# Third layer of a graph network: shifted between-tile work, two pairs a turn, a diagonal matrix as weight

**Profile.** How to read it: one execution, slowest core, us unless ns; L and a number is a source line. 1 busy time by engine, 2 the same in 40 slices (tenths; PEclk the granted TensorE clock), 3 DMA queues, 4 the chain that set the end, 5 groups by cost and what they waited for, 6 DMA issues and landing times. The chain is left out here.

```text
span 2769.1 us, 37444 instructions
## 1 busy us (share of the span) xinstructions
PE 1899.7 (69%) x7536; PEld 1314.3 (47%) x7536; DVE 1409.2 (51%) x2383; ACT 604.3 (22%) x1125; POOL 1194.4 (43%) x1315
## 2 busy tenths in 40 slices
PE   4000004977577688589975788888888888699997
PEld 3000003655355466355544555555555555366664
DVE  7678898755455523012226676566666566101111
ACT  0500000211121121001114544444444433100000
POOL 4374787777777200400017654455444444300010
PEclk9999999988788888699985676677678878689998
DMA  5887602744355420899934322222222212297885
GB/s 218 312 335 300 233 1 82 204 143 143 119 166 171 131 68 19 266 316 303 321 103 145 95 67 63 69 72 66 62 59 67 59 53 63 69 310 246 260 267 173
DMA packets 311819, 430.53 MB, mean 155 GB/s; under 512 B 32921, under 2 KB 284005, under 8 KB 304978
## 3 DMA queue, kind: packets, MB, share of 16 engines
q1 hardware_dynamic: 265618, 346.00, 37.9%
q0 software_dynamic: 46144, 83.84, 10.6%
HBM read 332.81 MB, written 97.01 MB: 155 GB/s over the span
## 5 line engine op out<-in xcount | busy, mean ns | idle before, releaser
L194 POOL DMA_INDIRECT big_a<-p_dram,pna_stage x464 | 441.5, 952 | 438.2 <-DVE banks L1424 324.7
L197 POOL DMA_INDIRECT dense<-dense_stage x456 | 476.2, 1044 | 165.7 <-issue 140.3
L612 PE MATMUL banks<-turned_w,xg 128*128 128x320 f32 x1000 | 312.4, 458 | 130.2 <-DVEq L771 118.0
L1524 PE MATMUL banks<-ident,m 128*128 128x128 f32 x904 | 215.9, 384 | 151.8 <-ACT m L1468 151.8
L600 PE MATMUL banks<-ident,wt 128*128 128x128 f32 x625 | 108.2, 314 | 299.6 <-DMA wt<-dense 297.8
L1599 PE MATMUL banks<-wt,big_b 128*128 128x320 f32 x1000 | 285.8, 446 | 23.7 <-DMA big_b<-x_dram 20.2
L612 PEld LDWEIGHTS banks<-turned_w,xg 128*128 128x128 f32 x1000 | 190.8, 203 | 213.8 <-issue 163.1
L1468 ACT ACTIVATE m<-z,pna_ok 128x256 f32 x452 | 204.9, 500 | 369.5 <-PE banks L1524 281.0
L783 DVE TENSOR_TENSOR big_b<-big_b,banks 128x640 f32<-128x640 f32 x250 | 205.3, 821 | 134.7 <-PE banks L612 97.5
L600 PEld LDWEIGHTS banks<-ident,wt 128*128 128x128 f32 x625 | 97.6, 207 | 325.6 <-issue 312.9
L1524 PEld LDWEIGHTS banks<-ident,m 128*128 128x128 f32 x904 | 141.0, 193 | 228.0 <-issue 228.0
(11 more groups left out here) (262 smaller groups left out, 2490.4 us busy)
## 6 DMA issues: line engine op xcount, KB each, us to landing
wt<-dense SPq DMA_DIRECT2D x375, 640.0 KB, 5.6
dense<-zeros SPq DMA_DIRECT2D x50, 1600.0 KB, 6.0
big_a<-p_dram,pna_stage POOLq DMA_INDIRECT x464, 2.7
dense<-dense_stage POOLq DMA_INDIRECT x456
big_b<-in_xT SPq DMA_DIRECT2D x1, 3200.0 KB, 11.7
big_c<-in_x SPq DMA_DIRECT2D x1, 3200.0 KB, 14.9
x_dram<-x1g SPq DMA_DIRECT2D x5, 640.0 KB, 3.3
big_b<-x_dram POOLq DMA_DIRECT2D x5, 640.0 KB, 8.8
```

The lines of the kernel that those rows point to most:

```text
L194: return nc.gpsimd.indirect_dma_start(to, None, table, IndirectOffsetOnAxis(ap=index, axis=0))
L197: return nc.gpsimd.indirect_dma_start(table, IndirectOffsetOnAxis(ap=index, axis=0), rows, None, **how)
L612: last = nc.tensor.matmul(banks[:, 4 + 2 * h + half, 0:HGT], xg[:, h * P:(h + 1) * P], turned_w[:, q, half * HGT:(half + 1) * HGT], start= ...
L1524: last = nc.tensor.matmul(bank[:, (2 * part + c) * P:(2 * part + c + 1) * P], data[:, u, c * P:(c + 1) * P], ident[:, :], start=False, sto ...
```

**Starting point.**

| | before |
|---|---|
| median time | 2757.09 us |
| the profiled execution's own time | 2770.81 us |
| its span | 2769.1 us |
| PE / DVE / ACT / POOL busy, share of the span | 69 / 51 / 22 / 43 % |
| stage of the third layer, 1454 to 2420 us | 966 us |
| busy in that stage, PE / DVE / ACT / POOL | 771 / 598 / 395 / 483 us |
| squares in that stage (one for each pair) | 226, mean 631 ns |
| z, max, min in that stage (one of each for each pair) | 226 each; mean 680, 689, 690 ns |
| VectorE's wait for ScalarE's square of the mean, 1600 to 2300 us | 200.1 us in 19 waits |
| ScalarE's wait for TensorE's use of m, same stretch | 221.4 us in 141 waits |

**Reference program.**

```python
m = relu(concat([h[src], h[dst]]) @ pre_W + pre_b)      # one row for each edge
s, q = segment_sum(m, dst), segment_sum(m * m, dst)
mean = s / deg;  std = sqrt(relu(q / deg - mean * mean) + EPS)
mx, mn = segment_max(m, dst), segment_min(m, dst)       # 0 where a node has no edge
agg = concat([mean, mx, mn, std])
h_t = relu(concat([h, agg, agg * amp, agg * att]) @ post_W + post_b)
x = layernorm(h + relu(h_t @ mix_W + mix_b))
```

**Change tried.** A turn of the loop now takes two pairs (a quad of slots); a tile's pairs are rounded up to whole quads. m and the square have two buffers of one pair each, and m is one activation of 512 columns. Slots that are not there hold the node's first edge again and are no longer set to zero; instead the first slot of a tile is multiplied by a diagonal matrix with degree + 1 - 4 x quads on its diagonal, and all others by the identity. So the products that transpose and add are plain float32 matmuls, without `is_transpose`. The square of the mean moves from ScalarE to VectorE, the residual part from two TensorE matmuls to VectorE's first step of ht, the turning of the extremes to the end of the turn before, and the last layer norm step one tile later; y, mv, rstd, dev and sq_mean get two buffers, and the turn counts of all tiles are loaded into registers ahead of the first.

```diff
+                s(nc.vector.scalar_tensor_tensor(weight[:, :], banks[:, 4, 0:NT], -4.0, deg_rank[:, :], ALU.mult, ALU.add))
...
+                    s(nc.vector.tensor_tensor(mean_sq[:, :], mean, mean, ALU.mult))
...
-                    s(nc.vector.tensor_copy(ht[:, :], banks[:, 6, 0:D]))
+                    s(nc.vector.tensor_tensor(ht[:, :], banks[:, 6, 0:D], big_d[:, t * D:(t + 1) * D], ALU.add))
...
+                        nc.vector.tensor_scalar(mats[:, 1 + t % MATS, :], ident[:, :], weight[:, t:t + 1], None, ALU.mult
+                                                ).then_inc(mats_ready, 1)
...
-                            for u in range(2):
-                                nc.scalar.activation(m[:, u, :], z[:, ds(at, 1), u * D:(u + 1) * D].rearrange("p o d -> p (o d)"),
-                                                     ACT.Relu, scale=pna_ok[:, ds(ok_at * 2 + u, 1)]).then_inc(m_ready, 1)
-                            nc.scalar.activation(sq[:, :, :], m[:, :, :], ACT.Square).then_inc(sq_ready, 1)
+                            for h in range(2):
+                                nc.scalar.activation(m[:, h, :], z[:, ds(at, 1), :].rearrange("p o d -> p (o d)"), ACT.Relu
+                                                     ).then_inc(m_ready, 1)
+                            for h in range(2):
+                                nc.scalar.activation(sq[:, h, :], m[:, h, :], ACT.Square).then_inc(sq_ready, 1)
...
-                        with pe.Fori(0, count):
-                                for u in range(2):
-                                    for c in range(2):
-                                        last = nc.tensor.matmul(bank[:, (2 * part + c) * P:(2 * part + c + 1) * P],
-                                                                data[:, u, c * P:(c + 1) * P], ident[:, :],
-                                                                start=False, stop=False, is_transpose=True)
+                        with pe.Fori(0, counts[t]):
+                                for h in range(2):
+                                    for c in range(4):
+                                        last = nc.tensor.matmul(bank[:, (2 * part + c % 2) * P:(2 * part + c % 2 + 1) * P],
+                                                                data[:, h, c * P:(c + 1) * P],
+                                                                mat if h == 0 and c < 2 else ident[:, :], start=False, stop=False)
...
-                        nc.tensor.matmul(banks[:, 6, 0:D], ident[:, :], big_d[:, (t - 1) * D:t * D], start=False, stop=False)
...
+                    if t < NT:
+                        pe.wait_ge(ends_ready, t + 1)
+                        for c in range(4):
+                            last = nc.tensor.transpose(turned5[:, c * P:(c + 1) * P],
+                                                       extremes[:, t % 2, c // 2, (c % 2) * P:(c % 2 + 1) * P], ident[:, :])
```

More of the change, by code:

```diff
@@ L211, in build @@
         kcol = psb("kcol", [NT, 1])
[L212 removed]
+        plan_f = psb("plan_f", [1, 7, NT])
         plan_i = psb("plan_i", [1, 2, NT], I32)
@@ L640, in _ @@
                 s = Steps(dve, plan_step)
-                kf, pairs_f, upto, tmp_f, flag = (plan_f[:, f, :] for f in range(5))
+                kf, pairs_f, upto, tmp_f, flag, quads_f, upto_q = (plan_f[:, f, :] for f in range(7))
                 ki, tmp_i = plan_i[:, 0, :], plan_i[:, 1, :]
@@ L689, in _ @@
                 dve.sem_inc(plan_ready, 1)
+                s(nc.vector.tensor_copy(ki, pairs_f))
                 s(nc.vector.tensor_copy(tmp_f, windows))
-                s(nc.vector.tensor_scalar(tmp_i[:, 0:1], upto[:, NT - 1:NT], 7.0, None, ALU.add))
-                s(nc.vector.tensor_scalar(pairs_f, pairs_f, flag[:, 2:3], None, ALU.mult))
                 s.settle()
-                s(nc.vector.tensor_scalar(tmp_f, tmp_f, flag[:, 1:2], float(WINDOW // 2), ALU.mult, ALU.mult))
-                s(nc.vector.tensor_scalar(tmp_i[:, 0:1], tmp_i[:, 0:1], 3, None, ALU.arith_shift_right))
+                s(nc.vector.tensor_scalar(ki, ki, 1, None, ALU.add))
+                s(nc.vector.tensor_scalar(tmp_f, tmp_f, flag[:, 1:2], float(WINDOW // 4), ALU.mult, ALU.mult))
                 s.settle()
-                s(nc.vector.tensor_tensor(pna_pairs, tmp_f, pairs_f, ALU.add))
+                s(nc.vector.tensor_scalar(ki, ki, 1, None, ALU.arith_shift_right))
+                s.settle()
+                s(nc.vector.tensor_copy(quads_f, ki))
+                s.settle()
+                s(nc.vector.tensor_tensor_scan(upto_q, quads_f, zeros[0:1, 0:NT], 0.0, ALU.add, ALU.add))
+                s.settle()
+                s(nc.vector.tensor_tensor(pairs_f, upto_q, quads_f, ALU.subtract))
+                s(nc.vector.tensor_scalar(tmp_i[:, 0:1], upto_q[:, NT - 1:NT], 3.0, None, ALU.add))
+                s(nc.vector.tensor_scalar(quads_f, quads_f, flag[:, 2:3], None, ALU.mult))
+                s.settle()
+                s(nc.vector.tensor_scalar(pna_offs, pairs_f, 4.0, None, ALU.mult))
+                s(nc.vector.tensor_scalar(tmp_i[:, 0:1], tmp_i[:, 0:1], 2, None, ALU.arith_shift_right))
+                s(nc.vector.tensor_tensor(pna_quads, tmp_f, quads_f, ALU.add))
                 s(nc.vector.tensor_reduce(flag[:, 3:4], tmp_f, AX.X, ALU.add))
+                s.settle()
                 s(nc.vector.tensor_copy(flag[:, 0:1], tmp_i[:, 0:1]))
@@ L702, in _ @@
                 s.settle()
-                s(nc.vector.scalar_tensor_tensor(pna_rings, flag[:, 3:4], 0.125, flag[:, 0:1], ALU.mult, ALU.add))
+                s(nc.vector.scalar_tensor_tensor(pna_rings, flag[:, 3:4], 0.25, flag[:, 0:1], ALU.mult, ALU.add))
+                s.settle()
                 s = Steps(dve, table_step)
@@ L1196, in build @@
         psb5 = maker(late)
-        RING, ZR, HALF_RING = 8, 8, 4
+        RING, ZR, HALF_RING, MATS = 8, 8, 4, 4
         gath = big_a[:, 0:RING * 2 * D].rearrange("p (j d) -> p j d", j=RING)
         z = psb5("z", [P, ZR, 2 * D])
-        m, sq = psb5("m", [P, 2, D]), psb5("sq", [P, 2, D])
+        m, sq = psb5("m", [P, 2, 2 * D]), psb5("sq", [P, 2, 2 * D])
+        beyond = RING * 2 * D
+        extremes = big_a[:, beyond:beyond + 4 * D].rearrange("p (two e d) -> p two e d", two=2, e=2)
+        y5 = big_a[:, beyond + 4 * D:beyond + 6 * D].rearrange("p (two d) -> p two d", two=2)
+        mats = big_a[:, beyond + 6 * D:beyond + 6 * D + (1 + MATS) * P].rearrange("p (m n) -> p m n", n=P)
+        quads_row, weight = psb5("quads_row", [1, NT]), psb5("weight", [P, NT])
         pna_stage = psb5("pna_stage", [P, 2, BLOCK], I32)
@@ L1227, in build @@
         mixed = banks[:, 7, D:2 * D]
-        MAX_V = E * P
+        MAX_W = E * P
         def slow_window5(pool, t, loads):
@@ L1344, in _ @@
             def _(dve):
-                v_reg = dve.alloc_register("pna_dve_v")
-                dve.reg_mov(v_reg, 0)
+                w_reg = dve.alloc_register("pna_dve_quad")
+                dve.reg_mov(w_reg, 0)
+                counts = [dve.value_load(pna_quads[0:1, t:t + 1], min_val=1, max_val=E) for t in range(NT)]
                 s = Steps(dve, step5)
                 dve.sem_inc(run_done, 2 * RING)
+                nc.vector.tensor_copy(quads_row[:, :], pna_quads).then_inc(quads_ready, 1)
+                s(nc.vector.tensor_copy(mats[:, 0, :], ident[:, :]))
+                dve.wait_ge(quads_psum, 1)
+                s(nc.vector.scalar_tensor_tensor(weight[:, :], banks[:, 4, 0:NT], -4.0, deg_rank[:, :], ALU.mult, ALU.add))
+                s.settle()
+                s(nc.vector.tensor_scalar(weight[:, :], weight[:, :], 1.0, None, ALU.add))
+                s.settle()
                 dve.wait_ge(w_in5, 80)
@@ L1358, in sums_of @@
                         dve.wait_ge(abc_psum, t - 1)
-                    if t >= 1:
-                        dve.wait_ge(std_ready5, t)
+                        dve.wait_ge(std_ready5, t - 1)
                     nc.vector.tensor_tensor(aggt[:, t % 2, 0:2, :], at[:, 0:2, :], row[:, None, :].to_broadcast([P, 2, P]),
                                             ALU.mult).then_inc(mean_ready, 1)
-                    s(nc.vector.tensor_tensor(sq_mean[:, :].rearrange("p (c n) -> p c n", n=P), at[:, 2:4, :],
+                    s(nc.vector.tensor_tensor(sq_mean[:, t % 2, :].rearrange("p (c n) -> p c n", n=P), at[:, 2:4, :],
                                               row[:, None, :].to_broadcast([P, 2, P]), ALU.mult))
                 def variance_of(t):
+                    dve.wait_ge(mean_ready, t + 1)
+                    mean = aggt[:, t % 2, 0:2, :].rearrange("p c n -> p (c n)")
+                    s(nc.vector.tensor_tensor(mean_sq[:, :], mean, mean, ALU.mult))
                     s.settle()
-                    dve.wait_ge(mean_sq_ready, t + 1)
-                    s(nc.vector.tensor_tensor(sq_mean[:, :], sq_mean[:, :], mean_sq[:, :], ALU.subtract))
```

(99 more changed lines are left out.)

91 lines of the change are left out of this document (34 added, 57 removed).

**Outcome.** Faster: a run takes 4.2% less time than it did.

The changed kernel takes 2645.17 us, the median of 4 runs (2642.18 to 2649.11); beside them the kernel before took 2757.64 us. The ratio is 0.9583, with a 95% interval of 0.9542 to 0.9624: about 112 us less. The profiled execution took 2649.11 us, its span is 2647.4 us.

A forecast was written before the change was run, and what follows sets the result against it. TensorE was taken to set the third layer's pace: 440 us for 119 quads, 338 between tiles and 40 added make 818 against 932, about 115 us less. Forecast 2640 us, 2570 to 2725 in 8 of 10 cases.

The forecast's parts named there:

- a gain of 115 us: Third layer on TensorE: 818 us against 932, so about 115 us go; faster by over 0.2% with chance 0.87.
- The work between tiles: Third layer, TensorE between tiles: residual matmuls and the lower-clock stretch go, leaving 13.5 us x 25 = 338, from 15.1 a tile.
- The loop's terms: Third layer's loop: 16 plain matmuls of 0.21 us, with handovers about 3.7 us a quad; 119 quads, 440 us.
- The 2.45: Third layer before the change: us per pair in 226 x 2.45; pairs took 2.61 at the lower clock, 2.15 at the higher.
- a stretch at the lower clock: Third layer, between tiles: this stretch goes along with the residual matmuls, leaving 13.5 us a tile against 15.1.
- The 40 us added for gathers and for the lower clock: Third layer: 40 us added for gathers, close to a bound in the first, largest tiles, and for lower-clock stretches.
- The strongest way to the other side: Third layer: clock stays 0.73, new TensorE work takes 1000 us, some 68 more; kernel about 2825 us; slower: chance 0.11.
- the loop's pauses mostly close: Third layer's loop: clock fell where TensorE paused in each pair; these pauses mostly close, which speaks against the clock staying 0.73.

**Why the prediction was right, and what it mis-sized.**

**The main cause.** The prediction forecast a gain of 115 us, and it was 112. TensorE set the pace of the third layer, and lost time in each pair because it and ScalarE took turns on the single buffer of m. With two buffers each for m and its square TensorE doesn't pause: it is busy 100 of 100 us at the full clock, and two pairs take it 3.57 us instead of 4.3 to 5.2. Taking the second buffers away again from the changed kernel gave 2745 us, which is 100 of the 112 us. The traces put it in the same place: the pair loops add up to 542 us in the kernel before, 546 us in the changed kernel with one buffer each, and 448 us in the changed kernel. So the rest of the change (the higher clock, m in one activation and the doubled products together) left the loops about as long as they were, and the buffers shortened them. The work between tiles fell from 345 to 311 us, with one buffer or with two, most of it with the clock. The medians show less of this, 13 us between the kernel before and the one with one buffer each: the profiled execution was 13 us above the median for the first and 7 below it for the second.

**The loop's terms held.** The prediction took 0.21 us for a plain matmul of 128 columns, from two mix matmuls in the kernel before, 16 of them in a quad, and 0.3 us for handovers: 3.7 us. Measured were 0.22 us each and no time for handovers: 3.57. It took 119 quads, and there were 119. The layer before was put at 226 x 2.45 + 25 x 15.1 = 932 us, and was 931. The 2.45 was given without its working, but the trace bears it out: of the pairs that another one follows in their tile 128 took 2.6 us and 73 took 2.15 to 2.19, and that is 2.45 on average; the last pair of a tile took 1.87.

**The work between tiles: right in sum, but nearly all of it came from the clock.** Forecast 13.5 us a tile, measured 13.4 against 15.1. The prediction gave this to the removed residual matmuls and to a stretch at the lower clock. The second did nearly all: with the work between tiles put back where it was, but the loop as changed, it took 13.58 us, and the kernel 2649 us instead of 2645. With plain matmuls as the only change to the kernel before it was 13.59 us as well. VectorE's 200 us of waiting for ScalarE's square of the mean looked large in the profile and lay off the path; to remove it gained nothing that could be measured. That holds too with transposes in place of the plain matmuls, where VectorE was the busiest engine: 2553.9 us with the moved work and 2554.6 us without.

**The 40 us added for gathers and for the lower clock.** The layer's 799 us less 119 x 3.575 and 25 x 13.4 leave 38 us, so the size held, for an allowance that was not worked out from rows. It is the start, where gathers set the pace and TensorE is busy only 15 of 20 us, and the last turns that fill it; from 1560 to 2240 us, between them, the clock stayed at 1.00.

**The strongest way to the other side did not come.** It was that the clock stays at its average of 0.73 and doubled TensorE work makes the kernel slower (2825 us). The reason given against it was that the loop's pauses mostly close. That the clock rose is shown, but the closed pauses can't be the whole reason: with plain matmuls as the only change, and a pause of 0.79 us in every 2.66 us, the clock was at 1.00 as well. And a higher clock bought with doubled products was no gain by itself: that kernel took 2773 us, 0.4% more than before, 33 us less between tiles and 44 us more in the pair loops. The Trainium skill, TensorE: Matmul & The Clock Gate, Part 1, says that the throttled clock is the default and activity releases it; the traces agree in so far as stretches of 20 us show 0.50 to 1.00 in the kernel before and 1.00 throughout from 1500 to 2300 us in the one with twice the products.

**What the prediction did not separate.** It treated the plain matmuls as a price inside the sum and did not ask what they cost. With transposes in their place, the weights of the repeated slots left out, the kernel took 2554 us: 91 us less, and then VectorE was the busy engine, at 94 to 95 of 100 us. So the change's other parts are worth about 204 us, and its way of handling repeated slots gives 91 of them back. That kernel counts repeated slots, so the 91 us are the price of this way and not a saving at hand: no run shows what another way of handling them costs. The Trainium skill, Perfetto Trace Analysis, section Transposes, says to do logical transposes as transposes and not as standard matmuls; the trace agrees, with four products of 128 columns in 0.42 us against 0.89 at the same clock.

**What the second buffers don't explain.** How much a part is worth depends on what stands beside it. With transposes, one buffer each and the old work between tiles, but two pairs a turn, m in one activation, counts loaded ahead and no 0/1 factor, the kernel already took 2631 us against 2761, 130 us less; the buffers then gave 76 us more. So without the plain matmuls these parts are worth more than the buffers. Two pairs took 3.58 us there, TensorE at 1.00. What that gain is made of can be estimated from the two traces, whose executions are 145 us apart (2771 and 2626 us). The 128 pairs at the lower clock had taken some 0.45 us more each than those at the higher, 58 us, and the work between tiles fell from 345 to 318 us, so the clock is about 85 of the 145. The pair loops fell by 117 us in all (542 to 425); the 59 that the clock leaves of it go with m, which took 0.91 us for a pair in two pieces and takes 0.63 in one, and with the longer turn, and no run parts these two. Nor was it tried which of them raised the clock. With plain matmuls, the same parts with one buffer each and the moved work made 28 us (2773 to 2745).

**Two costs.** The turn counts of the 25 tiles are loaded into registers ahead of the first tile, and the first gather comes 16.6 us after the layer's start (1463.59 to 1480.23) instead of 2.8 us (1455.80 to 1458.58). Most of this is hidden, since before the change the engines waited for a weight DMA there: the first matmul comes 17.3 us after the start instead of 15.5, and the first product of m 23.4 us instead of 20.8. And the layer itself started 7.8 us later; but over eight profiles its first matmul came at 1464 and 1471 us in the two with the old tables of slots and between 1469 and 1481 us in the six with the new ones, so how much of it the tables cost stays open.

**What to carry to other kernels.**

Two engines that take turns on one buffer lose both handovers in each turn: read the turn's length from the start of one weight load to the next, and compare it with what the engine's instructions need back to back; the second buffer pays where the bounding engine is one of the two. A long wait of an engine that runs ahead is no gain in waiting: look whether the bounding engine's gap changes with it. When a part of a change adds work to the engine that sets the pace, price that part alone: here it took 91 of 204 us. And undo a part both in the changed kernel and in a simpler one before calling it the cause: the second buffers were worth 100 us in one and 76 us in the other.

**What the runs showed of the hardware that was not expected.**

- The share of time that TensorE is busy over a long stretch does not tell which clock it had. From 1900 to 2000 us it was busy 85 of 100 us at 0.73 with transposes and one pair a turn, 87 at 1.00 with plain matmuls and one pair a turn, and 87 at 1.00 with transposes and two pairs a turn, all with one buffer. Part of this is that the lower clock itself fills the time. The kernel before around the moment when its clock fell, and the kernel with transposes, two pairs a turn and one buffer, whose clock stayed up, in the stages view:

```profile
1925.00:1934.00 9.00, 5.22 (x35) 3.43 (x33) 8.69 (x19) 5.59 (x12) 7.01 (x9) 1.00 0.35 102
1934.00:1945.00 11.00, 8.31 (x35) 6.79 (x36) 1.08 (x3) 6.70 (x14) 3.77 (x5) 0.50 0.21 60
...
1912.00:1929.00 17.00, 11.96 (x79) 8.20 (x79) 12.69 (x26) 11.66 (x19) 13.32 (x16) 1.00 0.36 104
```

In the first row the weight loads stood still for 1.31 us in each pair of 2.15 us, in the last for 0.89 to 1.01 us in pairs of 1.73 to 1.85 us; with plain matmuls and one pair a turn it was 0.79 us in 2.66.
- At the higher clock plain float32 products against the identity take a little over twice the time of transposes: 8 of them pass in 1.79 us in the changed kernel, 0.22 us each, and 4 transposes in 0.42 us.
- A handover between ScalarE and TensorE costs more than the 0.2 us that I had put: from the end of the m matmuls to ScalarE's next m 0.36 us, and from its end to the next matmul 0.26 us.
